# Last block of the down projection: row tiles taken in halves and quarters, small arithmetic moved to GpSimd and ScalarE

## What was changed

- Tiles 3 to 5 are taken from PSUM in two halves, tile 6 in a half and two quarters, tile 7 in four quarters as before. Each piece has its own signal from TensorE, its own add, product and squares.
- The mean, its square and the start of the variance are computed by three small GpSimd instructions for tiles 0 to 6, with one or two more that join the sums of the pieces. ScalarE adds the pieces' squares by Identity activations with a bias, takes the last piece in the Ln itself, and computes the norm's bias too. VectorE keeps this small arithmetic only for tile 7.
- Tiles 0 and 2 are no longer added by an accumulating DMA: their x1 is loaded at the start of the last block, VectorE adds it, and they are stored plainly. Tile 6 goes the other way for three of its quarters; the last quarter is normed and added by VectorE and stored plainly.

```diff
-        [("x1r", [P, 2, D], F32), ("junk", [P, D], BF16)])
+        [("x1r", [P, 4, D], F32), ("junk", [P, D], BF16)])
...
+    x1_at = {0: 0, 2: 1, 6: 2, 7: 3}
...
     def means(tt):
 
         c = slice(tt, tt + 1)
+        nm_t[tt] = pg.put("gpsimd", lambda e: e.tensor_scalar_mul(
+            nmW[:, c], wsum[:, c], -1.0 / D), [w_t[(tt, None)]], "GP")
+        a = pg.put("gpsimd", lambda e: e.tensor_tensor(
+            mqW[:, c], nmW[:, c], nmW[:, c], ALU.mult), [nm_t[tt]], "GP")
+        mq_t[tt] = pg.put("gpsimd", lambda e: e.tensor_scalar(
+            vw[:, c], mqW[:, c], -1.0, EPS, ALU.mult, ALU.add), [a], "GP")
+
+    def rstd(tt):
+        c = slice(tt, tt + 1)
+        n = len(PIECES.get(tt, (0,)))
+        a = mq_t[tt]
+        for k in range(n - 1 if tt < LAST else 0):
+            a = pg.ac(lambda e, k=k: e.activation(
+                vw[:, c], qpart[:, tt, k:k + 1], AF.Identity, scale=1.0 / D,
+                bias=vw[:, c]), [a, sq_t[(tt, k)]])
+        q = (qlast[:, :] if tt == LAST else
+             qpart[:, tt, n - 1:n] if n > 1 else wsq[:, c])
+        a = pg.ac(lambda e: e.activation(
+            lnW[:, c], q, AF.Ln, scale=1.0 / D, bias=vw[:, c]),
+            [a, sq_t[(tt, n - 1 if n > 1 else None)]])
+        rw_t[tt] = pg.ac(lambda e: e.activation(
+            rW[:, c], lnW[:, c], AF.Exp, scale=-0.5), [a])
+        bw_t[tt] = pg.ac(lambda e: e.activation(
+            bW[:, c], nmW[:, c], AF.Identity, scale=rW[:, c],
+            bias=cN[:, c]), [nm_t[tt], rw_t[tt], cn_t[inv[tt]]])
...
+    def joined(tt):
+        n = len(PIECES[tt])
+        t = None
+        for k in range(1, n):
+            in0 = wpart[:, tt, 0:1] if k == 1 else wsum[:, tt:tt + 1]
+            t = pg.put("gpsimd", lambda e, k=k, in0=in0: e.tensor_tensor(
+                wsum[:, tt:tt + 1], in0, wpart[:, tt, k:k + 1], ALU.add),
+                [w_t[(tt, n - 1)], t], "GP")
+        w_t[(tt, None)] = t
+        means(tt)
+
+    def joined_last(tt):
+        c = slice(tt, tt + 1)
+        a = pg.dv(lambda e: e.reduce_sum(
+            wsum[:, c], wpart[:, tt, :], AX.X), [w_t[(tt, 3)]])
+        b = pg.dv(lambda e: e.reduce_sum(
+            wsq[:, c], qpart[:, tt, :], AX.X), [sq_t[(tt, 2)], eps_q])
...
+    two, four = ((0, 1), (2, 3)), ((0, 0), (1, 1), (2, 2), (3, 3))
+    PIECES = {3: two, 4: two, 5: two, 6: ((0, 1), (2, 2), (3, 3)), 7: four}
...
+        if tt not in PIECES:
+            if tt > 0:
+                acc_add(b, tt, banks, t)
+                rstd(tt - 1)
+            whole(tt)
+            if tt > 0:
+                normed(tt - 1)
+            if tt == 2:
+                add_up(1)
+                store(0, 0, R)
+                store(0, R, D)
+            continue
+        taken(tt, 0)
+        summed(tt, 0)
+        if tt in (4, 5):
+            store(2, (tt - 4) * R, (tt - 3) * R)
+        taken(tt, 1)
+        rstd(tt - 1)
+        if tt < LAST:
             normed(tt - 1)
+            summed(tt, 1)
+            for j in range(2, len(PIECES[tt])):
+                taken(tt, j)
+                summed(tt, j)
+            joined(tt)
+            if tt > 3:
+                add_up(tt - 1)
...
     tt = LAST
+    summed(tt, 1)
+    normed(tt - 1, 0, 3 * MQ)
+    add_up(tt - 1, 3 * MQ)
+    for j in (2, 3):
+        taken(tt, j)
+        summed(tt, j)
+    joined_last(tt)
     rstd(tt)
+    c = slice(tt - 1, tt)
+    nrm_t[tt - 1] = pg.dv(lambda e: e.tensor_scalar(
+        acc[:, tt - 1, 3 * MQ:], acc[:, tt - 1, 3 * MQ:], rW[:, c], bW[:, c],
+        ALU.mult, ALU.add), [bw_t[tt - 1], sq_t[(tt - 1, 2)]])
+    store(tt - 1, 3 * MQ, D)
     for k in range(4):
+        normed(tt, k * MQ, (k + 1) * MQ)
+        store(tt, k * MQ, (k + 1) * MQ)
```

More of the change, by code:

```diff
@@ L169, in build_nc @@
     nmW = sb("nmW", [P, DT])
-    wpart = sb("wpart", [P, 2, NQ])
-    qpart = sb("qpart", [P, 2, NQ])
+    wpart = sb("wpart", [P, DT, NQ])
+    qpart = sb("qpart", [P, DT, NQ])
+    mqW = sb("mqW", [P, DT])
+    qlast = sb("qlast", [P, 1])
     def views(size, *groups):
@@ L839, in build_nc, with acc_part @@
     part_t = {}
[L841 to L845, removed]
+    def acc_part(tt, ks, banks, name):
+        src = ps[:, banks[0]:banks[-1] + 1, :].rearrange("p a b -> p (a b)")
+        acc_t[(tt, name)] = pg.dv(lambda e: e.tensor_tensor(
+            acc[:, tt, ks], acc[:, tt, ks], src, ALU.add),
+            [part_t[banks[-1] % 4], acc_t[tt]])
+        for bk in banks:
+            tok_bank[bk] = (acc_t[(tt, name)],)
     def down_mm(b, tt, banks, order, sig):
@@ L980, in build_nc @@
     acc_add(b, 0, (0, 1, 2, 3), t)
-    x1_at = {6: 0, 7: 1}
+    x1_at = {0: 0, 2: 1, 6: 2, 7: 3}
     x1_ld = {}
-    for tt in (6, 7):
-        x1_ld[tt] = pg.dma("sync", f"xo{tt}", x1r[:, x1_at[tt], :],
-                           t_y.ap()[tt * P:(tt + 1) * P, :],
+    for tt, s in x1_at.items():
+        lo = 3 * MQ if tt == 6 else 0
+        x1_ld[tt] = pg.dma("sync", f"xo{tt}", x1r[:, s, lo:],
+                           t_y.ap()[tt * P:(tt + 1) * P, lo:],
                            [spill[inv[tt]], w_free[NM - 1]])
@@ L990, in build_nc, with scaled @@
     LAST = DT - 1
[L992 to L996, removed]
+    def scaled(tt, ks, s, name):
+        w_t[(tt, name)] = pg.dv(lambda e: e.scalar_tensor_tensor(
             acc[:, tt, ks], acc[:, tt, ks], 1.0, dsB[:, ks], ALU.mult,
[L998 to L1003, removed]
+            ALU.mult, accum_out=s), [acc_t[(tt, name)], ds_ld])
@@ L1004, in squares @@
+    def squares(tt, ks, s, name):
+        sq_t[(tt, name)] = pg.ac(lambda e: e.activation(
             junk[:, ks], acc[:, tt, ks], AF.Square, accum_out=s),
-            [w_t[(tt, k)], junk_t[0], w_free[NM - 1]])
-        junk_t[0] = sq_t[(tt, k)]
+            [w_t[(tt, name)], junk_t[0], w_free[NM - 1]])
+        junk_t[0] = sq_t[(tt, name)]
     def means(tt):
         c = slice(tt, tt + 1)
-        a = w_t[(tt, None)]
+        nm_t[tt] = pg.put("gpsimd", lambda e: e.tensor_scalar_mul(
[4 more added lines that the diff above has]
+            vw[:, c], mqW[:, c], -1.0, EPS, ALU.mult, ALU.add), [a], "GP")
@@ new lines, in normed, with add_up, store @@
+    def normed(tt, lo=0, hi=D):
+        c, ks = slice(tt, tt + 1), slice(lo, hi)
+        nrm_t[tt] = pg.ac(lambda e: e.activation(
+            acc[:, tt, ks], acc[:, tt, ks], AF.Identity,
+            scale=rW[:, c], bias=bW[:, c]), [bw_t[tt]])
+    def add_up(tt, hi=D):
+        pg.put("gpsimd", lambda e: e.dma_start(
+            t_y.ap()[tt * P:(tt + 1) * P, :hi], acc[:, tt, :hi],
+            accum_op=ALU.add), [nrm_t[tt], spill[inv[tt]]], "ya", 16)
+    def store(tt, lo, hi):
+        ks = slice(lo, hi)
+        d = pg.dv(lambda e: e.tensor_tensor(
+            acc[:, tt, ks], acc[:, tt, ks], x1r[:, x1_at[tt], ks], ALU.add),
+            [nrm_t[tt], x1_ld[tt]])
+        pg.dma("sync", f"y{lo // MQ}", t_y.ap()[tt * P:(tt + 1) * P, ks],
+               acc[:, tt, ks], [d])
@@ new lines, in joined @@
+    def joined(tt):
[14 more added lines that the diff above has]
+            wsq[:, c], qpart[:, tt, :], AX.X), [sq_t[(tt, 2)], eps_q])
+        a2 = pg.dv(lambda e: e.scalar_tensor_tensor(
+            vw[:, c], wsum[:, c], -1.0 / (D * D), wsum[:, c],
+            ALU.mult, ALU.mult), [a])
+        mq_t[tt] = pg.dv(lambda e: e.scalar_tensor_tensor(
+            vw[:, c], wsq[:, c], 1.0 / D, vw[:, c], ALU.mult, ALU.add),
+            [a2, b])
@@ L1012, in means @@
         nm_t[tt] = pg.dv(lambda e: e.tensor_scalar_mul(
             nmW[:, c], wsum[:, c], -1.0 / D), [a])
[L1014 to L1063, removed]
-        means(tt)
@@ L1066, in joined_sq, with whole @@
[L1066 to L1069, removed]
+    def whole(tt):
+        acc_t[(tt, None)] = acc_t[tt]
+        scaled(tt, slice(0, D), wsum[:, tt:tt + 1], None)
+        squares(tt, slice(0, D), wsq[:, tt:tt + 1], None)
+        means(tt)
+    two, four = ((0, 1), (2, 3)), ((0, 0), (1, 1), (2, 2), (3, 3))
+    PIECES = {3: two, 4: two, 5: two, 6: ((0, 1), (2, 2), (3, 3)), 7: four}
@@ new lines, in cols, with taken, summed @@
+    def cols(tt, j):
+        lo, hi = PIECES[tt][j]
+        return slice(lo * MQ, (hi + 1) * MQ)
+    def taken(tt, j):
+        lo, hi = PIECES[tt][j]
+        acc_part(tt, cols(tt, j),
+                 [4 * (tt % 2) + k for k in range(lo, hi + 1)], j)
+    def summed(tt, j):
+        scaled(tt, cols(tt, j), wpart[:, tt, j:j + 1], j)
+        q = (qlast[:, :] if (tt, j) == (LAST, 3) else
+             qpart[:, tt, j:j + 1])
+        squares(tt, cols(tt, j), q, j)
+    eps_q = pg.dv(lambda e: e.memset(qpart[:, LAST, 3:4], EPS * D))
@@ L1071, in build_nc @@
     junk_t = [None]
-    for tt in range(DT - 2):
+    for tt in range(DT):
+        banks = (0, 1, 2, 3) if tt % 2 == 0 else (4, 5, 6, 7)
         if tt > 0:
[L1074 to L1085, removed]
-            normed(tt - 1)
-            add_up(tt - 1)
@@ L1090, in part @@
[L1090 to L1107, removed]
-    tt = LAST
```

(13 more changed lines are left out.)

## The program it belongs to

```python
def _layernorm(x, axis=-1, eps=1e-5):
    m = jnp.mean(x, axis=axis, keepdims=True)
    v = jnp.var(x, axis=axis, keepdims=True)
    return (x - m) / jnp.sqrt(v + eps)
...
        g = jnp.einsum('th,ih->ti', xf, gate_w) * gate_s
        u = jnp.einsum('th,ih->ti', xf, up_w) * up_s
        hdn = jax.nn.silu(g) * u
        out = jnp.einsum('ti,hi->th', hdn, down_w) * down_s
...
    x = x + _layernorm(_L0_attn_ref(_layernorm(x, axis=-1), L0_attn_A_l, L0_attn_r_l, L0_attn_B_l, L0_attn_C_l), axis=-1)
    x = x + _layernorm(_L0_ffn_ref(_layernorm(x, axis=-1), L0_ffn_gate_w, L0_ffn_up_w, L0_ffn_down_w, L0_ffn_gate_s, L0_ffn_up_s, L0_ffn_down_s), axis=-1)
```

## The kernel as it stood

| what | value |
|---|---|
| time, median of 3 runs | 1050.08 us (1050.04 to 1051.29) |
| time of the profiled execution | 1049.65 us |
| its span in the profile, slowest core | 1048.1 us (cores: 1045.5 to 1048.1) |
| PE busy | 1011.8 us (97%) |
| DVE busy | 592.0 us (56%) |
| ACT busy | 288.7 us (28%) |
| POOL busy | 52.6 us (5%) |
| chain that ended last: PE / DMA / ACT / DVE | 84% / 6% / 4% / 4% |

### Profiler output for the unedited kernel

One profiled execution on the slowest core, in us unless ns is written; L12 is line 12 of the kernel. 1 busy time (PEld: TensorE's weight loads), 2 busy tenths in 40 slices (PEclk: granted clock), 3 DMA queues, 4 the chain that ended last, 5 costly groups with the idle time before them and its releaser, 6 DMA issues.

```text
span 1048.1 us, 12964 instructions; the slowest of 8 cores (1045.5 to 1048.1 us)
## 1 busy us (share of the span) xinstructions
PE 1011.8 (97%) x4890; PEld 464.3 (44%) x4890; DVE 592.0 (56%) x815; ACT 288.7 (28%) x426; POOL 52.6 (5%) x99
## 2 busy tenths in 40 slices
PE   5899999999999999999999999999999999999993
PEld 2345455444444444444444444444444444444441
DVE  4655667644554655555555655555554655554576
ACT  3546676522011112112112111111121111112266
POOL 0000000110001001001001010010010010001010
PEclk9999999999999999999999999999999999999997
DMA  8503331768326527428329229238248247339488
GB/s 231 115 1 122 120 122 79 131 112 132 66 44 97 105 41 115 87 41 131 71 41 149 53 45 157 41 60 142 41 72 130 41 83 119 56 65 162 120 126 196
DMA packets 18348, 101.09 MB, mean 96 GB/s; under 512 B 2160, under 2 KB 2288, under 8 KB 9456
## 3 DMA queue, kind: packets, MB, share of 16 engines
q0 software_dynamic: 13680, 75.77, 43.2%
q1 hardware_dynamic: 4608, 24.50, 6.7%
HBM read 152.95 MB, written 16.78 MB: 162 GB/s over the span
## 4 chain that ended last, share of the span: by engine, by line
PE 84%; DMA 6%; ACT 4%; DVE 4%; issue 2%; POOL 0%; DVEq 0%; ACTq 0%; POOLq 0%
PE ps L816 44%; PE ps L854 27%; PE ps L454 5%; DMA dwb<-dw 5%; PE ps L749 3%; PE ps L423 2%; DVE xr L519 1%; ACT pc L345 1%; ACT lc L556 1%; DMA bcb<-bc 1%; ACT lc L479 1%; DMA xr<-xtop 1%; DVE acc L843 0%; ACT att L435 0%; PE ps L373 0%
## 5 line engine op out<-in xcount | busy, mean ns | idle before, releaser
L816 PE MATMUL ps<-bop,wr 128*128 128x512 bf16 x2352 | 519.9, 379 | 0.0
L816 PEld LDWEIGHTS ps<-bop,wr 128*128 128x128 bf16 x2352 | 230.0, 98 | 277.3 <-issue 0.3
L854 PE MATMUL ps<-dwb,hdn 128*128 128x512 bf16 x1344 | 307.2, 379 | 1.4 <-DMA dwb<-dw 1.4
L869 DVE TENSOR_TENSOR acc<-acc,ps 128x2048 f32<-128x2048 f32 x70 | 160.1, 2287 | 213.3 <-PE ps L854 213.3
L854 PEld LDWEIGHTS ps<-dwb,hdn 128*128 128x128 bf16 x1344 | 131.1, 98 | 161.0 <-issue 3.9
L789 ACT COPY tmp<-ps 128x512 f32<-128x512 f32 x126 | 73.3, 581 | 348.0 <-PE ps L816 348.0
L797 DVE TENSOR_TENSOR tmp<-tmp,ps 128x512 f32<-128x512 f32 x126 | 86.4, 685 | 94.2 <-ACT tmp L789 47.0
L454 PE MATMUL ps<-att,xT 128*128 128x512 bf16 x512 | 117.4, 379 | 0.5 <-DVE xT L352 0.5
L776 DVE TENSOR_TENSOR wr<-wr 128x1024 bf16<-128x1024 bf16 x168 | 114.1, 686 | 4.6
L727 ACT ACTIVATE sg<-tmp,cpks 128x512 bf16<-128x512 f32 x63 | 45.5, 722 | 237.7 <-DVE tmp L797 237.7
L454 PEld LDWEIGHTS ps<-att,xT 128*128 128x128 bf16 x512 | 49.5, 98 | 58.3 <-issue 1.0
(11 more groups left out here) (96 smaller groups left out, 400.8 us busy)
## 6 DMA issues: line engine op xcount, KB each, us to landing
wr<-gu POOLq DMA_DIRECT2D x44, 1024.0 KB, 10.0
dwb<-dw POOLq DMA_DIRECT2D x42, 512.0 KB, 18.0
xr<-x SPq DMA_DIRECT2D x8, 1024.0 KB, 6.9
y<-xr SPq DMA_DIRECT2D x8, 1024.0 KB, 3.9
y<-acc POOLq DMA_DIRECT2D x6, 1024.0 KB, 8.9
xr<-xtop SPq DMA_DIRECT2D x4, 512.0 KB, 9.1
x1r<-y SPq DMA_DIRECT2D x2, 1024.0 KB, 7.2
dsB<-dsr SPq DMA_DIRECT2D x1, 1024.0 KB, 12.9
```

The lines of the kernel that those rows point to most:

```text
L816: t = pg.pe(lambda e, c=c: e.matmul(ps[:, bk, :], wr[:, m % WS, ws, c * P:(c + 1) * P], bop[:, bs, c, :], start=(k in (1, 2, 5) and c == 0 ...
L854: t = pg.pe(lambda e, gi=gi, li=li, hc=hc: e.matmul(ps[:, banks[hc], :], hdn[:, gi % HS, tt * P:(tt + 1) * P], dw_at(gi)[:, hc * MQ:(hc + ...
L869: acc_t[tt] = pg.dv(lambda e: e.tensor_tensor(dst, dst, src, ALU.add), [t, acc_t[tt]])
```

## Measured

About level: a run takes 0.24% more time than it did.

The changed kernel takes 1052.81 us (median of 13 runs) against 1050.23 us for the kernel before in the same comparison. The ratio is 1.0024, with a 95% interval of 1.0017 to 1.0032: slower by 2.6 us, and clear of noise. The profiled execution took 1053.53 us.

A forecast was written before the change was run, and what follows sets the result against it. TensorE was taken to bound the kernel to about 1031.0 us, with 17 us of tail; tile 7's norm at 1036.0, then 3.7 and 4.0, ends near 1044. Allowing for DMA, 3.5 us gain: 1046.6 us, range 1044.9 to 1049.2.

The forecast's parts named there:

- TensorE's work stays as it is: Up to the last matmul: TensorE bounds the kernel until about 1031.0 us, and the change leaves its work alone.
- VectorE catches up with TensorE: In the last tiles: halves arrive earlier and waits for ScalarE go; last product done near 1033 instead of 1036.7 us.
- the adds for tiles 0 and 2: In the idle time of tiles 2 to 5: about 4.9 us of extra VectorE adds.
- Its way to a slower kernel: Tile 6's five small GpSimd instructions, 1 us each or more, delay its Ln: 1052 us; slower by over 0.2%: chance 0.08.
- A term that was mis-sized: In the tail: after ScalarE's remaining work, tile 7's norm starts at about 1036.0 us instead of 1040.1.
- The step that failed: At the end: four quarters of norm and last add take 3.7 us, a store lands after 4.0: end near 1044.
- a small overlap: In the tail: three quarters of tile 6's 8.9 us accumulating transfer run into tile 7's stores; gain taken as 3.5 us.

## Looking back

### Why the prediction was wrong

**The main cause.** The change makes the kernel 2.6 us slower (1052.81 against 1050.23 us), because the tail behind TensorE's last matmul is bound by the DMA engines and the change puts more DMA time into it (DMA time is the time that the packets took, over the 16 engines). Three quarters of tile 6, which VectorE added and SyncE stored plainly before, now go by an accumulating transfer that is issued last of all. Per MB, such transfers took 5.0 to 5.6 us of all 16 engines in the tails of the slowest cores before and after, and plain stores 2.7 to 3.2 us; in the means of the cores of all six kernels it was 4.9 to 6.8 against 2.8 to 3.8 us. The same 3.9 MB behind the last matmul took 15.5 us of DMA time before and 18.1 us after on these cores, and 16.5 and 18.9 us in the mean of the cores. With tile 6 stored plainly again, and all the rest of the change kept, the kernel took 1050.19 us: the loss was gone. With that transfer alone put into the kernel before, it took 1054.37 us, 4.4 us more.

**What was right.** The prediction said that TensorE's work stays as it is (48.24 us from the block's first add to the last matmul in both traces), that VectorE catches up with TensorE through the halves and without its waits for ScalarE (its last product ends 1.6 us after the last matmul, forecast 2.0, before 5.8), and that the adds for tiles 0 and 2 fit into VectorE's idle time. Its way to a slower kernel, a slow chain of small instructions on GpSimd that delays ScalarE, didn't come about: most of the small instructions there take 0.19 to 0.22 us, tile 6's five are done within 2.0 us, and ScalarE takes up their result only when its own squares are through. That this way's time, 1052 us, lies near the measured one is luck.

**A term that was mis-sized.** Tile 7's norm was to start 5.0 us after the last matmul and starts 6.0 us after it. ScalarE isn't waiting there; it works off tile 5's norm, two squares of tile 6 and one of tile 7 before it gets to tile 6's root. That cost 1 us of the expected 4.1.

**The step that failed.** The prediction had a store land 4.0 us after its issue and an end near 1044 us, against 1048.1 us in the trace before: a gain of 4.1 us, of which it kept 3.5. So it put only some 0.6 us to the DMA engines. The 4.0 us were read where the accumulating transfers were already through: between 1042 and 1044 us of the trace before, plain packets moved alone. In the changed kernel three stores are issued between 1038 and 1042 us, while 96 accumulating packets and not one plain packet move on the slowest core; the other seven show the same. A 256 KB store takes 8.9 us to land, and the stretch from the start of tile 7's norm to the end grows from 8.6 to 13.8 us in the mean of the cores: 5.2 us, more than the 3.1 us that the arithmetic gained. The prediction did see that tile 6's transfer runs into tile 7's stores, but it priced that as a small overlap at the end of a chain of arithmetic, and did not see that most of the stores' packets would come through only when the accumulating transfers are nearly done. The engines were already 91% busy behind the last matmul before the change. There the sum that matters is of DMA time, and not of the steps up to the last store.

**Where the arithmetic's gain is.** It is real but hidden behind the accumulating transfers. With tile 6 stored plainly, the norm of tile 7 starts 3.1 us earlier than before, and the kernel took 1050.19 us, the time of before. With tiles 5 and 6 both plain, so that tile 4's transfer is the last, 11.5 us of DMA time are left behind the last matmul of the slowest core (10.8 us in the mean of the cores), and the kernel took 1047.98 us, 2.0 us faster than the kernel before.

**A second cost.** The second half of tile 2 is stored at 1020.38 us, beside tile 3's accumulating transfer, and lands after 14.3 us. With it stored some 5 us earlier, as seen from the last matmul, the transfers of tiles 3 to 5 landed in 9.6 us instead of 14.8, and the kernel took 1051.46 us, 1.35 us less than the change as it was made. This and tile 6's transfer load the same backlog, so the two savings need not add up; a kernel with both mended wasn't tried.

**Why an accumulating transfer costs more** is open. The page "DMA: Bandwidth & Descriptors" of the Trainium skill, section "Rules for kernel authors", says that an accumulating DMA reads its destination and writes it later. The higher price per MB in the traces (5.0 to 5.6 us against 2.7 to 3.2) would fit that; how much of it is the read, no run here shows.

### What to carry to other kernels

Before counting on earlier arithmetic at the end of a kernel, look at the DMA share behind the last matmul: at 91%, as here, the end was a sum of transfer times, and only fewer, cheaper or earlier transfers moved it. Use accumulating transfers early, where the queue has time, and plain stores with the add on a compute engine for the last tiles; here the last accumulating transfer had to be two tiles earlier than in the change before the faster arithmetic showed. A change that swaps the two kinds for some tiles should be priced by DMA time per MB and by when each is issued, not by MB. And a landing time should be read with the same transfers queued ahead of the store as it will meet in the new kernel.

### What the runs showed of the hardware

Plain stores and accumulating transfers side by side cost more than one after the other during TensorE's last tiles. Beside tile 3's accumulating transfer, a 512 KB store took 14.3 us to land; issued ahead of that transfer, it took 4.6 us. With the store moved ahead, the same 8.4 MB took 40.6 us of DMA time instead of 43.0.

In the tail, plain stores hardly moved at first while accumulating transfers were under way. In the changed kernel, 89 to 116 accumulating packets and no plain one moved between 5 and 9 us after the last matmul, on each of the eight cores, with three stores issued. In the kernel before with tile 6's transfer added, five stores were issued from 1040.0 to 1044.2 us on core 0; between 1042 and 1046 us 80 accumulating and 7 plain packets moved, at 120 GB/s, and between 1046 and 1050 us 57 accumulating and 430 plain ones, at 263 GB/s.

The price of an accumulating transfer was not fixed. In the means of the cores it was 5.3 us per MB in the tail of the kernel before, and 6.3 us with tile 6's transfer added to that kernel. By the prices of the slowest cores before and after, moving the 0.79 MB of tile 6 from plain stores to such a transfer would cost about 2 us (an estimate); put alone into the kernel before, it cost 4.4 us. What sets the price wasn't taken apart.
